# Two attentions: first shift ahead of the projection, row maxima in BF16, maxima ahead of the normalisation

### What does this kernel compute?

```python
scores = jnp.einsum('bhqd,bhkd->bhqk', Q, K) * scale
scores = jnp.where(attn_mask, jnp.float32(-1000000000.0), scores)   # first attention only
probs = jax.nn.softmax(scores, axis=-1)
ctx = jnp.einsum('bhqk,bhkd->bhqd', probs, V)
return ctx @ W_o + b_o                                              # added to x
```

### What does the change do?

Four edits, all in the attention. The maxima and minus the identity are stored in BF16 where they were FP32R. VectorE does the maxima of tile t+1 ahead of the normalisation of tile t-2. PE does the first shift of tile t+1 ahead of the projection of tile t-3, the second stays behind it. With a mask, the first two mask products of a tile wait only for the exponentials of the first half of the tile before.

```diff
@@ -154,7 +154,7 @@
     before = always("before", [P, P], BF16)
     head_of_row = always("head_of_row", [P, HH])
     side_of_row = always("side_of_row", [P, 2])
-    minus_ident = always("minus_ident", [P, P], F32R)
+    minus_ident = always("minus_ident", [P, P], BF16)
     head_of_pair = always("head_of_pair", [P, PCH, HEADS])
     expert_id = always("expert_id", [P, EXPERTS])
     pair_id = always("pair_id", [P, TILES, TOPK])
@@ -722,7 +722,7 @@
         PR = [space(st, "PR", [P, HEADS, KPAD]) for _ in range(2)]
         PHT = [space(st, "PHT", [P, PCH, P], F16) for _ in range(2)]
         PLT = [space(st, "PLT", [P, PCH, P], F16) for _ in range(2)]
-        mx = [space(st, "mx", [P, HEADS], F32R) for _ in range(2)]
+        mx = [space(st, "mx", [P, HEADS], BF16) for _ in range(2)]
         rden = space(st, "rden", [P, HEADS])
         CX = [space(st, "CX", [P, HEADS, HD]) for _ in range(2)]
         CT = space(st, "CT", [P, KC, P])
@@ -796,7 +796,8 @@
                     if h == 0 and not below(t, 2):
                         dve.wait_ge(shifted, 2 * t - 2)
                     m = mx[u][:, h * HH:(h + 1) * HH].rearrange("p (r j) -> p r j", r=2)
-                    dve.tensor_reduce(m, half(h), X_AXIS, ALU.max).then_inc(max_ready, 1)
+                    with nc.allow_low_precision("any shift near the maximum gives the same quotient"):
+                        dve.tensor_reduce(m, half(h), X_AXIS, ALU.max).then_inc(max_ready, 1)
 
                 def low(t, u, g):
                     lo, hi = CHUNKS[g]
@@ -822,11 +823,11 @@
                                       ALU.add).then_inc(added, 1)
 
                 def body(t, u):
-                    if ok(t - 2):
-                        norm(t - 2, u)
                     if ok(t + 1):
                         maximum(t + 1, 1 - u, 0)
                         maximum(t + 1, 1 - u, 1)
+                    if ok(t - 2):
+                        norm(t - 2, u)
                     if ok(t):
                         low(t, u, 0)
                     if ok(t - 3):
@@ -882,13 +883,15 @@
             def _(pe):
                 def scores(t, u):
                     b = t // BT
-                    if not below(t, 1):
-                        pe.wait_ge(expd, 2 * t)
                     if masked:
                         for r in range(GROUPS):
+                            if t and r % 2 == 0:
+                                pe.wait_ge(expd, 2 * t - 1 + r // 2)
                             pe.matmul(psS[:, r, 0:GW].rearrange("p (j k) -> p j k", k=KEYW)[:, :, 0:KEYS], ident_b[:],
                                       mask8[:, t % BT:t % BT + 1, :].to_broadcast([P, HG, KEYS]),
                                       start=True, stop=False, skip_group_check=True)
+                    elif t:
+                        pe.wait_ge(expd, 2 * t)
                     for c in range(KC):
                         for r in range(GROUPS):
                             rows = slice(r * GROUP, (r + 1) * GROUP)
@@ -953,12 +956,13 @@
                     if ok(t):
                         turn_probs(t, u, 0)
                         turn_probs(t, u, 1)
+                    if ok(t + 1):
+                        shift(t + 1, 1 - u, 0)
                     if ok(t - 3):
                         project(t - 3)
                     if from_end(t, TILES, 1):
                         tail.tensor(pe, t - TILES)
                     if ok(t + 1):
-                        shift(t + 1, 1 - u, 0)
                         shift(t + 1, 1 - u, 1)
                     if ok(t):
                         turn_probs(t, u, 2)
```

### What does the profiler show before the change?

One profiled execution on the slowest core, in us unless ns is written; L12 is line 12 of the kernel. 1 busy time (PEld: TensorE's weight loads), 2 busy tenths in 40 slices (PEclk: granted clock), 3 DMA queues, 4 the chain that ended last, 5 costly groups with the idle time before them and its releaser, 6 DMA issues. The chain is left out here.

```text
span 1310.1 us, 26011 instructions
## 1 busy us (share of the span) xinstructions
PE 1155.2 (88%) x8528; PEld 809.1 (62%) x8528; DVE 763.1 (58%) x2032; ACT 515.0 (39%) x1049; POOL 409.6 (31%) x495
## 2 busy tenths in 40 slices
PE   7799999688875399999998077999989999999998
PEld 4368887555542278888887035888855555554554
DVE  4167778668743156667666694888853343424331
ACT  6545555233320135544543156666532222213221
POOL 5260000267776455555566164200000000000000
PEclk9889999798878599999999598999999999999999
DMA  9199300245267355555552850000000000000000
GB/s 182 11 283 393 111 2 2 69 78 117 95 228 222 97 178 160 157 178 166 151 158 67 317 204 13 2 2 2 3 1 1 17 17 17 1 16 16 17 17 17
DMA packets 100754, 123.94 MB, mean 95 GB/s; under 512 B 33984, under 2 KB 76051, under 8 KB 100631
## 3 DMA queue, kind: packets, MB, share of 16 engines
q1 hardware_dynamic: 86807, 87.98, 23.1%
q0 software_dynamic: 13824, 34.38, 7.5%
HBM read 61.78 MB, written 64.72 MB: 97 GB/s over the span
## 5 line engine op out<-in xcount | busy, mean ns | idle before, releaser
L1847 PE MATMUL psA<-H,B 128*128 128x512 f16 x1024 | 223.5, 379 | 0.0
L1774 DVE SCALAR_TENSOR_TENSOR H<-psA,H 128x512 f16<-128x512 f32 x128 | 88.3, 690 | 209.8 <-ACT H L1815 209.8
L1533 POOL DMA_INDIRECT y_rows<-YB,pair x160 | 155.5, 972 | 122.6 <-DVE YB L1588 63.5
L1815 ACT ACTIVATE H<-psA 128x512 f16<-128x512 f32 x128 | 76.4, 597 | 254.2 <-PE psA L1847 254.2
L1847 PEld LDWEIGHTS psA<-H,B 128*128 128x128 f16 x1024 | 100.2, 98 | 119.3
L203 POOL TENSOR_SCALAR var<-mv 128x4 f32<-128x4 f32 x32 | 13.4, 419 | 511.5 <-DVE mv L197 510.4
L1643 PE MATMUL psH<-W,XT 128*128 x640 | 167.2, 384 | 0.0
L1206 POOL DMA_INDIRECT x_rows<-XN,slot_s x128 | 131.4, 1026 | 51.6 <-issue 47.3
L806 DVE TENSOR_TENSOR PLT<-psT,PHT 128x512 f16<-128x512 f32 (+1 forms) x192 | 113.9, 595 | 38.7 <-ACT PHT L857 38.1
L857 ACT ACTIVATE PHT<-psT 128x512 f16<-128x512 f32 (+1 forms) x192 | 94.4, 525 | 103.4 <-PE psT L916 103.4
L1643 PEld LDWEIGHTS psH<-W,XT 128*128 128x128 f32 x640 | 110.7, 193 | 9.0 <-issue 0.3
(11 more groups left out here) (249 smaller groups left out, 2048.6 us busy)
## 6 DMA issues: line engine op xcount, KB each, us to landing
XG<-x_rows SPq DMA_DIRECT2D x160, 134.0 KB, 2.5
y_rows<-zero_row SPq DMA_DIRECT2D x4, 4096.0 KB, 27.2
G<-y_rows SPq DMA_DIRECT2D x7, 2048.0 KB, 10.1
x_rows<-zero_row SPq DMA_DIRECT2D x33, 134.0 KB, 3.6
X<-in_x SPq DMA_DIRECT2D x8, 512.0 KB, 6.9
QT<-in_w SPq DMA_DIRECT2D x1, 4096.0 KB, 18.8
out_x<-OUT SPq DMA_DIRECT2D x8, 512.0 KB, 2.9
y_rows<-YB,pair POOLq DMA_INDIRECT x160
```

Source lines behind the costliest of these rows:

```text
L1533: pool.indirect_dma_start(y_rows[:, :], bass.IndirectOffsetOnAxis(ap=pair[u // HALF][:, u % HALF:u % HALF + 1], axis=0), YB[u][:], None, b ...
L1774: dve.scalar_tensor_tensor(out=H[layer][1][:, o], in0=psA[k % 4][:], scalar=0.0, in1=H[layer][0][:, o], op0=ALU.max, op1=ALU.subtract).the ...
L1847: last = pe.matmul(psA[k % 4][:], W[:, c, o * P:(o + 1) * P], src[part][:, c], start=n == 0, stop=n == 2 * n_in - 1)
```

### How long did it take before?

| what | value |
|---|---|
| median of 3 runs | 1307.38 us |
| the profiled execution | 1311.8 us, span 1310.1 us |
| first attention, its maxima | from 66.2 us to about 226 us |
| second attention, its maxima | until 949.7 us |
| 130 to 170 us (first): PE, DVE, ACT busy | 40.00, 31.73, 22.74 of 40 us |
| 850 to 900 us (second): PE, DVE, ACT busy | 49.89, 42.80, 31.50 of 50 us |
| PE clock granted in both stretches | 1.00 |

### What was expected?

The prediction took a loop through PE and VectorE, closed by the third transposes' wait for the first subtraction, to bound both attentions. It summed 1307.4 + 21 + 16, less a little for the end tiles, to 1343 us, range 1328 to 1352.

### Did it help?

Run time went up by 2.3%.

The changed kernel takes 1336.79 us, the median of 8 runs (1335.36 to 1339.66), against 1307.04 us of the kernel before beside it (8 runs, 1304.68 to 1309.04): 29.8 us more, a ratio of 1.0231 (95% interval 1.0218 to 1.0244). It is slower.

What follows compares the result with a forecast made beforehand.

Steps and rivals of the forecast that it cites:

- the loop between PE and VectorE: Both attentions: maxima, normalisation, first subtraction, PE's third transposes to next scores; 21 us longer in the first, 16 in the second.
- One term: First attention: the normalisation between maxima and subtraction adds 0.67 us to each of 32 tiles, 21 us.
- a little: Tiles at both ends of the attentions: a small unsized deduction from 1307.4 + 21 + 16, giving 1343 us.
- one wait: PE's third chunk of transposes waits for VectorE's first subtraction of the same tile, whose PSUM bank it overwrites.
- beside the loop: Attentions: faster BF16 weight loads, earlier first shift and half-tile mask start only make PE wait longer for the subtraction.
- The rival in the prediction: Both attentions: PE's stream alone bounds, BF16 returns 0.2 us in each of 64 tiles, 13 us; 1294 us, faster 0.08.

### Why was the prediction right in its direction and near in its size, and what it missed?

**The main cause is the normalisation in the loop between PE and VectorE.** The prediction said that the reciprocal and the product of the normalisation, moved from VectorE's idle time ahead of the maxima to the place between maxima and first subtraction, lengthen every tile, 1343 us in all. Measured were 1336.8 against 1307.0 us. That one move, made alone on the kernel before, took 1335.7 against 1303.9 us; and with the move kept but PE's two waits on VectorE (the third chunk of transposes for the subtraction, the context transposes for the residual addition) put behind the value products, the time was 1298.6 against 1304.6 us. So it is not more work and not VectorE's order as such, but a delay in front of operations that PE waits for, and behind which PE still has to make the scores that VectorE needs next.

**One term was too large, and there were too many tiles.** The prediction gave 0.67 us to each of 32 tiles of the first attention, 21 us. The steady period rose from 5.08 to 5.70 us, by 0.62, since the two operations of the normalisation (0.25 and 0.42 us long) overlap a little with their neighbours on VectorE. The second attention was given 0.5 us per tile, 16 us; it rose from 4.61 to 5.16, by 0.55. But only some 26 steps of each attention run at the steady period. As a whole the attentions grew by 12.7 and 13.6 us in the profiled executions. The sum for the first one, 21 us, is the miss. Before the change some of its early tiles were already slower than steady, at 5.25 to 5.86 us; and at the end of each attention, where no maxima follow, the changed order is shorter: the last steps between two reciprocals go from 7.07, 5.94 and 5.34 to 6.14, 5.90 and 3.94 us in the first attention. The prediction had taken only "a little" off for the ends. The rest of the kernel, outside the attentions, took some 5 us less in the changed kernel's profile than in that of the kernel before. The spans of the two profiles, 1331.9 and 1310.1 us, therefore differ by less than the medians.

**It named one wait where there are two.** The prediction closed the loop through the third chunk of transposes, which needs the PSUM bank of the first. The context transposes behind it wait for the residual addition, VectorE's next operation, and that wait ends last, by under 0.1 us: their matmuls start 0.33 us after those of the third chunk in the kernel before and in the changed one, and 0.25 us where PE waits for neither. That the sum came out near all the same has a plain reason and some luck: the normalisation delays the subtraction and the addition alike, and the time that the prediction counted from the subtraction's end to the next maxima, 2.96 us, held the addition's wait in it. With the third chunk alone moved behind the value products the time rose to 1355.6 us, and PE stood before the context transposes instead; with both moved it fell to 1298.6. The Trainium skill, "PSUM — Partial Sum Buffer", section "PSUM bank collisions raise a hardware error", says to guard PSUM with semaphores by bank and quadrant rather than by address. By that rule the context transposes must wait although they write other columns than the addition reads. The trace shows the wait, 0.77 us in the kernel with only the third chunk moved, and no run here shows what happens without it.

**The rest of the change was not all harmless.** The prediction put the early first shift, BF16 and the mask's split wait beside the loop. For BF16 and the split wait that holds: with only these two left the ratio to the kernel before was 1.0005 (0.9993 to 1.0017). The early first shift is different. With the normalisation put back and the shift left early, the kernel took 1312.1 against 1303.9 us: the projection ends later, the residual addition waits for it and starts 0.77 instead of 0.59 us after the subtraction starts, and the loop is 0.18 us longer (5.26 for 5.08 us per tile). With the shift put back as well, the ratio is the 1.0005 above. In the changed kernel this cost is hidden: the projection ends at 143.94, and VectorE, delayed by the normalisation, is done with the subtraction only at 144.51. The two costs, about 8 and about 30 us, therefore don't add.

**Why faster weight loads gave nothing.** The loads for the shift did shrink, from 190 ns to this:

```profile
L907 PEld LDWEIGHTS psS<-mx,minus_ident x256: 95/98/151, 65.8 to 973.8; 128*128 128x128 bf16 x128
```

The Trainium skill, "TensorE: Matmul & The Clock Gate", section "Weight-path perf modes — Fast Weight Load (FWL) and DoubleRow", gives about twice the speed for full 128-column weights that aren't FP32; the trace agrees, with 98 against 190 ns. But PE only reaches its wait earlier: on the order of the kernel before, BF16 and the split wait left the time where it was, 1304.7 against 1304.6 us. The rival in the prediction, that PE's stream alone bounds both attentions, that BF16 gives back 0.2 us per tile and the time falls to 1294 us, fell with this. A PE that counts as busy all the time (40.00 of 40 us before) was held by the loop all the same: matmuls overlap and their ends are modelled, so a wait of under 0.1 us per tile does not show in its busy time.

### What carries over to other kernels?

In a pipeline over several engines, find the loop: from an operation, through every wait, back to the same operation one tile later, and add what stands between. In this kernel the normalisation cost nothing in VectorE's idle time ahead of the loop's entry in the first attention, and 0.62 us of its 0.67 inside the loop, although VectorE's total work stayed the same. Before taking a wait away, look which other wait ends soon after it, here within 0.1 us. And before moving independent work behind a wait, see whether it can rather go ahead of it, as the value products could here.

### What did the runs show that was not expected?

The VectorE order that lost 2.3% became faster than the kernel before, by 0.47% (ratio 0.9953, 0.9939 to 0.9967), once PE did the value products ahead of its two waits: 4.99 and 4.45 us per tile. What was expected of that run was 5.2 and 4.6. Its sum gave 0.63 us to the third chunk and the context transposes together, which take 0.39 us there (141.32 to 141.71), so it counted a wait as work. No run has this order with FP32R, with the first shift late or with the normalisation put back, so how much of the 0.47% is due to PE's order alone stays open.

The profile names the wait in different ways in two rows of the same pair. In the changed kernel the weight load of the third chunk of transposes is said to wait 0.74 us for ScalarE's exponentials, its matmul 0.44 us for VectorE's subtraction. The matmul's row is the right one: the exponentials that this chunk reads were made one step earlier, and in every step looked at of the kernel before and of the changed one the load starts 0.11 or 0.12 us after the subtraction ends. With only the normalisation put back, the weight load of the context transposes shows 0.31 us as "issue", which is time without any wait that the profile sees, though it starts 0.12 us after the residual addition ends.
